# Second chunk's first scores and third projection ahead of the first chunk's last value products, and the first feed-forward unit one pair later

## The edit

On TensorE, the second chunk's `scores(1, 0)` and `proj(1, 2)` are issued ahead of the first chunk's last `values_out` (block 3), and skipped at their old place. VectorE adds the relative part of that pair ahead of `first_sum(0)`, and ScalarE copies the third projection out ahead of its loop. The steps of the feed-forward unit 0 move to the next pair on all four engines; `norm_mid_first` moves behind the last pair's exponential, and `rstd_in(0)` behind the first's.

```diff
--- before.py
+++ after.py
@@ -397,6 +397,11 @@
         NS = len(STEPS)
 
         WINS = P // SUB // 2
+        FIRST_AHEAD = NP_
+
+        def n_of(c, p):
+
+            return c * NP_ + p
 
         def step_view(c, v, par):
 
@@ -675,7 +680,7 @@
                         add_mask(3, 1)
                     if p >= 1:
                         norm(c * NP_ + p - 1)
-                    if (c, p) == (1, 4):
+                    if (c, p) == (1, 5):
                         residual_first()
                 if c == 0:
                     prepare_weights()
@@ -1011,7 +1016,7 @@
                 gate(u)
                 key(u)
 
-            BEHIND = {1: turn_in, 2: gate_key, 3: value}
+            BEHIND = {2: turn_in, 3: gate_key, 4: value}
 
 
 
@@ -1025,12 +1030,13 @@
                 proj(0, p)
             for c in range(NC):
                 for p in range(NP_):
-                    scores(c, p)
+                    if n_of(c, p) != FIRST_AHEAD:
+                        scores(c, p)
                     if c == 0 and p in (3, 4):
                         t.wait_ge(value_loaded, 16)
                         need(t, wvo_ev, 2 * (p - 3))
                         value_weights(p - 3)
-                    if p + AHEAD[c] < NP_:
+                    if p + AHEAD[c] < NP_ and n_of(c, p) != FIRST_AHEAD:
                         proj(c, p + AHEAD[c])
                     if c == 0 and p == NP_ - 3:
                         proj(1, 0)
@@ -1073,6 +1079,11 @@
                     for v in range(1, CB):
                         weigh_values(c, v)
                     for k in range(CB):
+                        if k == CB - 1:
+                            t.wait_ge(ze_ev, NS)
+                            t.wait_ge(zo_ev, NS)
+                            scores(1, 0)
+                            proj(1, 2)
                         values_out(c, k)
                         if k < 2:
                             weigh_values(c, CB + 2 * k)
@@ -1338,12 +1349,12 @@
             for p in range(AHEAD[0]):
                 evac_proj(0, p)
             for c in range(NC):
-                if c == 1:
-                    rstd_in(0)
                 for p in range(NP_ + 1):
                     if p >= 1:
                         exp_s(c, p - 1)
-                    if (c, p) == (1, NP_ - 1):
+                    if (c, p) == (1, 1):
+                        rstd_in(0)
+                    if (c, p) == (1, NP_):
                         norm_mid_first()
                     if (c, p) == (0, NP_ - 3):
                         evac_proj(1, 0)
@@ -1362,13 +1373,13 @@
                     if (c, p) == (1, NP_ - 1):
                         evac_even(c, 0)
                     if c == 1:
-                        if p == 1:
+                        if p == 2:
                             turned(0)
-                        if p == 2:
+                        if p == 3:
                             gate_size(0)
                             log_one_plus(0)
                             relu_square(0)
-                        if p == 6:
+                        if p == 7:
                             rstd_mid(0)
                         if p == NP_:
                             turned_mid(0)
@@ -1376,6 +1387,7 @@
                     evac_probs(c, NP_ - 1)
                     for v in range(NS):
                         evac_even(c, v)
+                    evac_proj(1, 2)
 
             def log(n):
                 if n in ALL_ACT:
@@ -1726,9 +1738,10 @@
 
             for c in range(NC):
                 if c == 1:
+                    add_relative(1, 0)
                     first_sum(0)
                 for p in range(NP_ + 1):
-                    if p < NP_:
+                    if p < NP_ and n_of(c, p) != FIRST_AHEAD:
                         add_relative(c, p)
                     if (c, p) == (1, NP_):
                         evac_odd(c, 0)
@@ -1740,17 +1753,17 @@
                     if (c, p) == (0, 3):
                         add_mask(2, 1)
                     if c == 1:
-                        if p == 0:
+                        if p == 1:
                             norm_first(0)
-                        if p == 1:
+                        if p == 2:
                             mix(0)
-                        if p == 3:
+                        if p == 4:
                             log_sigmoid(0)
-                        if p == 4:
+                        if p == 5:
                             gate(0)
-                        if p == 5:
+                        if p == 6:
                             stats_mid(0)
-                        if p == 6:
+                        if p == 7:
                             shift_mid()
                 if c == 0:
                     for k in range(CB, BLK):
```

## The computation

```python
x = x + attn_a(layernorm(x))   # 16 heads of 64, a band of +-16 keys, relative keys, softmax
x = x + ffn(layernorm(x))      # sigmoid(xr @ W_r.T) * (relu(xk @ W_k.T)**2 @ W_v.T), xr and xk mixed with the previous token
x = x + attn_b(layernorm(x))   # 16 heads of 8, all tokens: (rotated q.k / q.k) @ v, then w_out
x = x + ffn(layernorm(x))      # the same weights

# the core of attn_a
attn = (einsum(q + content_bias, k) + einsum(q + relative_bias, rel_keys)) / sqrt(1024)
p = softmax(attn + band)
out = einsum(p, v) @ W_o + b_o
```

## Baseline

| | before |
|---|---|
| time, median of 2 runs | 227.17 us (226.69 to 227.65) |
| the profiled execution's time | 224.62 us |
| its span on the slowest core | 222.8 us (cores 221.0 to 222.8) |
| TensorE busy | 210.5 us, 94% of the span |
| VectorE busy | 158.5 us, 71% |
| ScalarE busy | 138.1 us, 62% |
| GpSimd busy | 99.5 us, 45% |
| end of the first chunk's last value product | 78.5 us into the span |
| first value product of the second chunk | 119.5 us into the span |

### Its profile

The page is one execution under the profiler, slowest core; times in us unless marked ns, Lnnn a source line. Parts: engine busy times, 40 slices in busy tenths (PEclk is TensorE's granted clock), DMA queues, the critical chain, the costliest instruction groups (busy, mean ns, idle before and its releaser), DMA issues.

```text
span 222.8 us, 4892 instructions; the slowest of 8 cores (221.0 to 222.8 us)
## 1 busy us (share of the span) xinstructions
PE 210.5 (94%) x1946; PEld 143.4 (64%) x1946; DVE 158.5 (71%) x264; ACT 138.1 (62%) x241; POOL 99.5 (45%) x130
## 2 busy tenths in 40 slices
PE   7989999989999999998798999999999999999993
PEld 2665567766788966776586888766644454555551
DVE  5654779886623089979858788876669979888443
ACT  2424588876422049997753765677869969887212
POOL 0092159778608713456628239101567607440000
PEclk9999999999999999999999999999999999999999
DMA  6949799902699500000000015100000000000000
GB/s 117 289 148 261 154 267 355 188 13 69 190 196 220 91 3 0 3 0 3 1 0 3 0 28 146 46 0 0 3 0 0 3 0 0 3 0 3 1 0 24
DMA packets 12693, 15.76 MB, mean 71 GB/s; under 512 B 864, under 2 KB 9600, under 8 KB 12288
## 3 DMA queue, kind: packets, MB, share of 16 engines
q1 hardware_dynamic: 12672, 15.46, 27.7%
HBM read 12.50 MB, written 2.97 MB: 69 GB/s over the span
## 4 chain that ended last, share of the span: by engine, by line
PE 68%; ACT 10%; DVE 10%; issue 4%; POOL 3%; DMA 3%; SPq 1%; DVEq 0%; ACTq 0%
PE ps L849 13%; PE ps L984 10%; PE ps L964 8%; PE ps L788 5%; PE ps L841 5%; PE ps L807 5%; PE ps L791 5%; PE ps L1004 4%; DMA x_tok<-in_x 3%; PE ps L816 2%; DVE sm L1564 2%; ACT arena L1386 2%; PE ps L757 2%; ACT arena L1391 1%; POOL sm L573 1%
## 5 line engine op out<-in xcount | busy, mean ns | idle before, releaser
L1725 DVE RECIPROCAL arena<-ps 128x257 f32<-128x257 f32 x23 | 40.0, 1768 | 8.7 <-PE ps L964 8.7
L849 PE MATMUL ps<-wvo,arena 128*128 128x128 f32 x256 | 31.3, 279 | 0.4 <-ACT kbuf L1331 0.4
L849 PEld LDWEIGHTS ps<-wvo,arena 128*128 128x128 f32 x256 | 29.4, 192 | 3.1 <-issue 1.3
L573 POOL TENSOR_TENSOR sm<-sm,mx 128x512 f32<-128x512 f32 x16 | 16.7, 1044 | 26.7 <-DVE mx L1568 26.7
L964 PE MATMUL ps<-xw,kbuf 32*128 32x257 f32 x256 | 22.9, 425 | 1.1 <-ACT arena L1386 0.6
L1386 ACT ACTIVATE arena<-ps 128x771 f32<-128x771 f32 x23 | 18.7, 813 | 6.8 <-PE ps L964 6.5
L1564 DVE TENSOR_TENSOR sm<-ps,rm 128x512 f32<-128x512 f32 x16 | 17.2, 1076 | 4.7 <-PE ps L807 3.5
L1391 ACT ACTIVATE arena<-arena 128x771 f32<-128x771 f32 x23 | 19.5, 846 | 0.6
L568 POOL TENSOR_TENSOR rm<-rm,mask 128x512 f32<-128x512 f32 x12 | 13.5, 1149 | 14.0 <-DMA rm<-relative 13.9
L1581 DVE COPY arena<-ps 128x512 f32<-128x512 f32 x16 | 10.9, 678 | 10.3 <-PE ps L841 10.3
L788 PE MATMUL ps<-xT,band 128*128 128x512 f32 x32 | 17.9, 640 | 0.1
(11 more groups left out here) (193 smaller groups left out, 404.3 us busy)
## 6 DMA issues: line engine op xcount, KB each, us to landing
rm<-relative SPq DMA_DIRECT2D x12, 256.0 KB, 6.6
xw<-normalised SPq DMA_DIRECT2D x4, 512.0 KB, 10.3
relative<-fbuf SPq DMA_DIRECT2D x6, 264.0 KB, 2.4
rest_in<-in_rest SPq DMA_DIRECT2D x1, 1545.5 KB, 13.6
band<-in_band SPq DMA_DIRECT2D x1, 1028.0 KB, 9.0
xw<-rotated SPq DMA_DIRECT2D x8, 128.5 KB, 2.6
rm<-relative SPq DMA_DIRECT2D x8, 128.0 KB, 3.4
arena<-in_value SPq DMA_DIRECT2D x1, 1024.0 KB, 10.9
```

The lines of the kernel that those rows point to most:

```text
L573: g.tensor_tensor(v, v, mx[:, n % 2].unsqueeze(2).broadcast_to([P, CB * 2, WIN]), ALU.subtract).then_inc(sub_done, 1)
L849: mm = t.matmul(ps[:, Y_BANKS[c][k // 2], (k % 2) * P:(k % 2 + 1) * P], zh[:, h, k * P:(k + 1) * P], wvo[:, h, :], start=(h == 0), stop=(h ...
L1725: d.reciprocal(recips(n)[:, ACT_ROWS, :], ps[:, fourth_bank(n), 0:NQ]).then_inc(r_dve, 1)
```

## On the chip

Run time went up by 2.8%.

| | before | after |
|---|---|---|
| time, median (10 and 11 runs) | 226.85 us | 232.11 us |
| ratio of the mean times, 95% interval | | 1.028 (1.023 to 1.033) |
| span, mean of the 8 cores (15 and 12 executions) | 222.6 us (222.2 to 223.1) | 229.3 us (228.6 to 230.6) |
| span of core 0 in the profiled execution | 222.7 us | 228.6 us |
| all cores' spans in it | 221.0 to 222.8 us | 228.2 to 232.1 us |

The kernel became slower by 2.8% in the mean and by 2.3% between the medians. Core 0 is used for reading, because its first chunk reaches the third value product at the same moment in both profiled executions; what differs behind that moment is the change's.

The account below looks back on a forecast made before the run. TensorE, nearly unbroken from 78.5 to 119 us, with its middle turn setting the end: 109.47 + 0.63 + 0.75 + 1.65 gives 112.5 us, 3.8 later, less 0.3 hidden, so plus 3.5 us: 230.7 us, range 227.8 to 232.1.

Parts of the forecast that it names:

- the change adds no work: TensorE, 78.5 to 119 us: no work added or removed; the second chunk's last scores expected at about their old time.
- the first sum, 3.0 us later: Start of the feed-forward unit: the first chunk's sum begins 3.0 us later, behind scores and projection brought ahead.
- the middle turn would start 3.8 us later: TensorE's turn for the middle projections: starts at 112.5 us instead of 108.68, waiting for ScalarE's four normalisations.
- the forecast's sum: Last pair's exponential on ScalarE: 109.47 + 0.63 + 0.75 us; with normalisations of 1.65 the turn comes at 112.5.
- some 11 us without slack: TensorE behind the middle turn: some 11 us of work without slack, on which all later stages hang.
- 0.3 us were taken off: Waits of the last two pairs: the delay hides 0.3 us of them, leaving plus 3.5 us.
- nothing behind would absorb the delay: Stages behind the middle turn: all hang on TensorE's work there, so the 3.8 us delay should reach the end.
- The strongest way to the other side: Later pairs' softmax runs ahead, normalisations are done by the turn, 2.1 us idle vanish: 225.1 us; no chance of its own.
- the three moments: TensorE's idle moments between 103 and 109 us: 0.64, 0.91 and 0.55 us, 2.1 us together.

## Review

### Why the forecast had the direction and not the size

The main cause of the measured outcome: the feed-forward unit's steps, one pair later, put the turn for the middle projections (the middle turn) at the head of TensorE's queue before its input was there. TensorE waited 4.71 us for it instead of 0.55, and after that gap ran at half clock (0.50), on core 0 for some 3 us. With the unit's steps moved alone, and the scores at their old place, the kernel took 1.026 times the time of before; the whole change took 1.028; the reordering of the scores alone took 1.008. In the kernel before, one line moved, the one that puts ScalarE's four normalisations behind the last pair's exponential, made the turn 2.86 us later, with half clock behind it on all eight cores, and took 1.018.

Point by point:

- That the change adds no work, and that bringing one pair's scores ahead doesn't bring the last pair's forward: this held. The second chunk's last scores started at 104.81 us on core 0 after the change and at 104.30 before, so not forward and half a microsecond late.
- That the first sum, 3.0 us later, is not the main cost: the forecast reckoned the delay from the normalisations and not from the sum. With only the scores and the projection brought ahead and the unit's steps at their old pairs, the middle turn came 1.32 us later, not 3.0. The forecast put nothing on this half of the change, though, and it cost 1.7 us alone (the span averaged over the cores and executions).
- That the middle turn would start 3.8 us later, because its normalisations stand behind the last pair's exponential and the statistics come late: the mechanism was right and the size 0.65 us short; it came 4.45 us later. The exponential ended at 110.95 us on core 0, 0.19 us behind the forecast's sum on this core's rows (110.76; its own 110.85 is of a core that stood 0.09 us later before). Then the forecast let the normalisations follow at once. In fact they waited another 0.39 us for the shift that VectorE computes from the statistics; that step had moved behind the last addition, a maximum and a sum, and itself took 0.97 us instead of 0.39. Moving the normalisations back ahead of the exponential in the changed kernel left the turn where it was, which shows that the shift held it as well.
- **The step that failed: the work behind the turn, "some 11 us without slack", from which 0.3 us were taken off.** The forecast carried the old duration, 10.79 us, behind a gap that had grown eightfold. It measured 12.2 to 13.5 us on the eight cores, 1.4 to 2.7 us more instead of 0.3 less, because the granted clock was 0.50 behind the gap and the 16 instructions of a value step took 2.08 us instead of 1.16. With 18 idle products put on TensorE into the gap of the changed kernel, the turn stayed where it was and the stretch was 10.8 us again on all cores.
- That nothing behind would absorb the delay: this held. On core 0 the turn's 4.45 us and the clock's 1.40 give 5.85 of the 5.9 us by which its span grew.
- The time: plus 3.5 us and 230.7 us were forecast, plus 5.3 us between the medians and 232.11 us were measured, just above the range's end of 232.1, and the loss passed 2%, to which a chance of 0.22 had been given. The missing part in the stretches is the clock's 1.4 to 2.7 us, the 0.3 us taken off, and the 0.65 us by which the turn came later than reckoned. By the span averaged over the cores and executions the loss was 6.7 us, so the median time lies nearer to the forecast than the stretches do. The slowest core of the profiled execution, core 7, had the longest stretch behind the turn, 13.5 us, but it also reached the third value product 2.2 us behind core 0, ahead of where the change acts.
- The strongest way to the other side, all softmax work running ahead and 2.1 us of TensorE's idle moments vanishing, did not come about: the three moments became 0.63, 0.68 and 4.71 us, 6.0 us together.

### What to carry to other kernels

Before moving a step of a side chain back, look for the point where the chain comes back into the queue of the engine that bounds the kernel: whatever stands ahead of the step there, on every engine that feeds it, can become that engine's wait, and several orders may hold it at nearly the same place, so that undoing one may show nothing: with the normalisations alone back ahead of the exponential in the changed kernel, the turn stayed where it was. If the forecast holds a new gap of several us on TensorE, the durations of the rows behind the gap must not be carried over; take the rows of some place where the clock was half. Let work that doesn't hang on the late step stand ahead of it in the queue, since that regained more here than filling the gap with idle products: with two value steps and a turn of probabilities ahead of the middle turn, core 0 of the profiled execution regained 3.47 us, and with idle products in the gap 1.40 (mean spans of 226.0 and 227.4 us, against 229.3 in the changed kernel; in the times of the slowest core the two are not told apart, 1.016 and 1.020).

### What the runs showed of the hardware that was not expected

The clock fell without a long gap, too. In a kernel with only the first scores and the third projection brought ahead, on core 3, TensorE's idle moments ahead of the middle turn were short, as in the kernel before, and yet the steps behind it ran slowly, with a mean granted clock of 0.84 from 106 to 117 us; cores 0, 1, 2, 4, 5 and 6 show 1.00 there with the same order of work, and core 7 also 0.84. TensorE's timeline of core 3 in that kernel:

```profile
105.04 0.66 PE L821 MATMUL ps<-ident,pr 128*128 128x128 f32 x4 [0.64 <-POOL pr L583]
...
108.72 0.66 PE L821 MATMUL ps<-ident,pr 128*128 128x128 f32 x4 [0.92 <-POOL pr L583]
109.92 0.66 PE L917 MATMUL ps<-ident,fbuf 128*128 128x128 f32 x4 [0.55 <-ACT fbuf L1296]
110.51 1.96 PE L846 MATMUL ps<-pt,xw 64*128 64x128 f32 x16
```

That cost these two cores 1.4 us (12.2 instead of 10.8 us behind the turn). Why two cores and not the others was not tried, and the reordering need not be the reason: over the executions that the ratios use, this kernel's mean granted clock was 0.998 and that of the kernel before 0.997, where some cores at 0.99 had spans 2 to 4 us longer than the others; no trace of one was kept.

A tiny operation of VectorE can last as long as GpSimd's. In the changed kernel, on core 0, first GpSimd's and then VectorE's timeline:

```profile
110.24 1.04 POOL L583 TENSOR_TENSOR pr<-pr,rtot 128x512 f32<-128x512 f32 x1
```

```profile
110.33 0.97 DVE L1698 SCALAR_TENSOR_TENSOR shift<-mv,rstd 128x4 f32<-128x4 f32 x1 [0.34 <-issue]
```

and the same two in the kernel before, on core 0:

```profile
105.28 1.04 POOL L573 TENSOR_TENSOR sm<-sm,mx 128x512 f32<-128x512 f32 x1 [1.63 <-DVE mx L1568]
```

```profile
105.95 0.39 DVE L1686 SCALAR_TENSOR_TENSOR shift<-mv,rstd 128x4 f32<-128x4 f32 x1
```

The shift, four elements a partition, ended 0.02 us after GpSimd's scaling, which had begun 0.09 us before it; in the kernel before it took 0.39 us and ended with a GpSimd operation that was already two thirds done. It is the same on all eight cores of all eight kernels: the shift ends 0.01 to 0.03 us after the GpSimd operation under way, and lasts 0.95 to 0.98 us where it began 0.08 to 0.11 us behind that operation's start (the five kernels with the unit one pair later), and 0.39 to 0.40 us where it began 0.66 to 0.67 us behind it (the other three). The Trainium skill, "GPSIMD Engine Reference", section "1. Specifications", says that GpSimd's interfaces to the on-chip memory are shared with VectorE and that VectorE's instructions with two inputs there contend for them; the shift is one, and its 0.97 us fit that. No run took GpSimd's operation away, so that GpSimd holds the shift up is a reading and not a proof.
